# Register loads of the vector engine behind the edge stage of a graph network: one load of 16 for two groups

## The chip, the cores and the metric

One core of a Trainium2 chip runs the kernel. The metric is the device time of one execution in microseconds (us), a median of repeated executions. The engines are called PE (matrix), DVE (vector), ACT (scalar), POOL and SP (the DMA issuer).

## The reference

Two layers over a graph of 12,500 nodes with 32 features and 200,000 edges, sorted by `dst`; each node has a residual.

```python
def layer0(x, past, future, edge_attr):           # past = src, future = dst
    x_p, x_f = x[past], x[future]
    fwd = concat([x_f, x_p, edge_attr], axis=1)   # 32 + 32 + 16
    bwd = concat([x_p, x_f, edge_attr], axis=1)
    flow = mlp(concat([fwd, bwd], axis=0), Wf1, bf1, Wf2, bf2)
    total = segment_sum(flow, concat([future, past]), n_nodes)
    return mlp(total, Wn1, bn1, Wn2, bn2)

h = relu(layernorm(x)); x = x + layer0(h, src, dst, edge_attr_16)
h = relu(layernorm(x)); x = x + segment_sum(h[dst], src, n_nodes)
```

## The kernel before

Nodes are held in blocks of 128, edges in tiles of 128. The sum of the first layer, `acc`, has 65 values a node for 98 blocks and stays in SBUF.

*The edge stage* goes over 104 windows of 16 tiles. For each tile it computes the hidden layer of both directions, adds the part that belongs to `dst` to `acc`, and scatters the other part as a record of 67 values into the DRAM tensor `records`, sorted by the block of `src`.

*The sums by source* read these records back, in 124 windows (`NS`) of 16 slots each. SP loads one window of 536 KB at a time into one of two places in `srec`. Four slots (`U`) make a group, four groups (`SG`) a window. For a group, DVE writes four one-hot matrices (`record_one_hot`, into `e_oh`, two buffers in turn), PE multiplies each with the records of its slot into a bank of `e_bank` (`sum_records`, two banks in turn), and DVE adds the four results to four blocks of `acc` (`add_step`). Which tile of `srec` a slot reads and which block of `acc` it is added to is known only at run time. It stands as integers in rows of a schedule on one partition each, and each engine loads what it needs into registers of its instruction stream, four at a time, with `four`:

```python
slot_row = sched[0:1, :]
tile_row = sched[32:33, 0:J]
blk = [sched[64:65, :], sched[96:97, 0:J]]
window = sched[32:33, J:J + NS]
keep_at = sched[96:97, J:J + NS]
```

The number in front is the partition: DVE takes the tiles from partition 0 and the blocks from partition 64. `tile_row` and `keep_at` are read by ACT, `slot_row` by PE too. The profile shows such a load as TENSOR_LOAD at L359, or at the line of a single `value_load` (L777, L1077); work of an engine's instruction stream has a q behind the engine.

The first 80 of the 124 windows are summed between the edges, one window for each edge window from the 24th on. The other 44 remain behind them; this stretch is called the tail here. There DVE runs a loop over windows with four steps each (`sum_step(s, m)`). Step n does three things: it loads the tiles of group n + 1 and the blocks of group n - 1; it waits until PE has summed group n - 1 (`ssum_ready`); and then it alternates four times between adding a result of group n - 1 and writing a one-hot of group n + 1. PE sums group n in the meantime. An add waits for the add before it (`dve_s`), as two slots can have the same block. In the last step of a window DVE waits for the next window's records (`ld_srec`). The last window is written out with constants in place of the loop's index.

SP issues the load of window s when PE has finished window s - 2 and ACT has copied two columns out of that window (`keep_columns`, L781 and L782).

*Behind the tail* come the node layers, the second layer norm and the sums over neighbours, in which POOL gathers rows and PE and DVE sum them.

The order of the work on each engine is as written; semaphores alone tie the engines. The schedule's rows are computed once by `source_schedule`, behind the first edge window.

Of the kernel before, what the change touches and what calls it, by code (L numbers as in the profile page):

```python
# [28 lines left out]
I32 = mybir.dt.int32  # L29
# [6 lines left out]
NB = -(-N // P)  # L36
U = 4
# [4 lines left out]
NI = -(-(-(-E // P) + NB) // W)  # L42
# [4 lines left out]
ACC = HID + 1  # L47
# [6 lines left out]
SG = 4  # L54
SWIN = SG * U
# [6 lines left out]
NS = sum(CW)  # L62
J2 = NS * SWIN
REC_AT = tuple(FIRST[c] + c * SWIN for c in range(K))
RT = REC_AT[-1] + CHUNKS[-1] + SWIN
SR = 2
DS0 = 2 * U
I0 = 24
SW = 4
TW = -(-(-(-E // P)) // W)  # L70
RING = 16
RG = 8 * W
NTW = TW
NT = TW * W
# [41 lines left out]
def build(nc, x, sd, tiles_in, ea, wdst_in, wsrc_in, wf2e_in, wn1_in, bn1_in, wn2_in, bn2_in, out):  # L116
    with ExitStack() as ctx:
# [62 lines left out]
        cmb_dst = rest[0:H3, 0:2 * U * P].rearrange("p (k u n) -> p k u n", k=2, u=U)  # L180
        assert RG * H3 // 2 <= 2 * LN_
        acc = sb("acc", [P, NBP, ACC])
        acc_flat = acc[:, :, :].rearrange("p b c -> p (b c)")
        jrow = sb("jrow", [NB, J2])[:, :]
        qsel = jrow[96:97, 0:NI * R].bitcast(I32)
        tile_of_slot = jrow[0:1, :].bitcast(I32)

        KT = NT + SWIN
        at_ = 2 * U * P
# [61 lines left out]
# [3 lines that stand above are left out]
# [28 lines left out]
        assert RG * H3 // 2 + U * P <= 2 * LN_  # L282
        h2g = ring_flat[:, LN_:LN_ + RING * W * D].rearrange("p (t f) -> p t f", f=D)
        assert LN_ + RING * W * D <= RG * P - 2 * KT
        bn2b = sb("bn2b", [P, D])
# [45 lines left out]
        pool_tick, act_tick, pe_tick, dve_tick = sem("pool_tick"), sem("act_tick"), sem("pe_tick"), sem("dve_tick")  # L331
        dve_d = sem("dve_d")
        ld_srec, kept = sem("ld_srec"), sem("kept")
        soh_ready, ssum_ready, dve_s = sem("soh_ready"), sem("ssum_ready"), sem("dve_s")
# [16 lines left out]
        e_bank = [pb[6], pb[7]]  # L351
# [228 lines left out]
        def _(pool):  # L580
# [91 lines left out]
            def slots_done(w):  # L672
# [3 lines left out]
                return min(CS[c] + t - FIRST[c] + NB - 1, J2 - 1) // U + 1  # L676
            assert RING % SW == 0 and RING & (RING - 1) == 0 and NB + 2 * W <= RING * W
            for w in range(TW):
                if w >= RING:
                    pool.wait_ge(nsum_ready, slots_done(w - RING))  # L680
                for t in range(w * W, w * W + W):
# [413 lines left out]
        def _(dve):  # L1095
            own = Chain(dve, dve_own)
# [161 lines left out]
            def source_schedule():  # L1258

                dve.wait_ge(src_n_ready, 1)  # L1260
                own.step(nc.vector.tensor_copy(edge_col[:, 0:2, :], pb[7][0:NB, 464:464 + 2 * K].rearrange("p (m c) -> p m c", c=K)))
                tile_ranges(K).then_inc(src_tiles_ready, 1)
                dve.wait_ge(src_tiles_ready, 1)
                slack_of(K, 1.0)
                dve.wait_ge(src_tend_ready, 1)
                own.step(nc.vector.tensor_copy(tend[:, :], pb[7][0:NB, 464 + 2 * K:464 + 3 * K]))
                for c in range(K):
                    cols = slice(CS[c], CS[c] + CW[c] * SWIN)
                    ins = nc.vector.tensor_scalar(ge_src[:, cols], jrow[:, cols], float(-CS[c]), tend[:, c:c + 1], ALU.add, ALU.is_ge)
                ins.then_inc(src_ge_ready, 1)  # L1270
                for n, (c, at, n_cols) in enumerate(BLOCKS):
                    dve.wait_ge(src_sched_ps, n + 1)
                    nc.vector.tensor_copy(e0s[:, at:at + n_cols], pb[7][0:1, 0:n_cols]).then_inc(src_sched_read, 1)
                dve.wait_ge(src_sched_read, len(BLOCKS))
                dve.wait_ge(src_base_copied, len(BLOCKS))
                own.link(nc.vector.tensor_scalar(blk[0], base_row[0][0:1, :], 1.0 / P, None, ALU.mult))
                own.step(nc.vector.tensor_tensor(e0s, e0s, jrow[0:1, :], ALU.add))
                for c in range(K):
                    cols = slice(CS[c], CS[c] + CW[c] * SWIN)
                    own.link(nc.vector.tensor_scalar(e0s[:, cols], e0s[:, cols], float(REC_AT[c] - CS[c]), float(REC_AT[c] + CHUNKS[c]), ALU.add, ALU.min))  # L1280
                own.wait()
                steps = e0s.rearrange("p (s j) -> p s j", j=SWIN)
                own.link(nc.vector.tensor_copy(window, steps[:, :, 0]))
                own.link(nc.vector.tensor_tensor(window_f, steps[:, :, 0], repeat_off[:, :], ALU.subtract))
                for c in range(K):
                    cols, wins = slice(CS[c], CS[c] + CW[c] * SWIN), slice(CS[c] // SWIN, CS[c] // SWIN + CW[c])
                    own.link(nc.vector.tensor_scalar(keep_at[:, wins], steps[:, wins, 0], float(-c * SWIN), None, ALU.add))
                    own.link(nc.vector.tensor_scalar(tile_of_slot[:, cols], e0s[:, cols], float(-c * SWIN), None, ALU.add))
                own.wait()
                own.link(nc.vector.tensor_tensor(slot_row.rearrange("p (s j) -> p s j", j=SWIN), steps, bcast(window_f, SWIN), ALU.subtract))  # L1290
                own.step(nc.vector.tensor_scalar(need[:, :], tile_of_slot.rearrange("p (s j) -> p s j", j=SWIN)[:, :, SWIN - 1], 4, None, ALU.arith_shift_right))
                own.step(nc.vector.tensor_scalar(window_f, need[:, :], 1.0, None, ALU.add))
                own.step(nc.vector.tensor_copy(need[:, :], window_f))
                entry, sums_ = jrow[32:33, 0:J], jrow[64:65, 0:NI * R]
                own.step(nc.vector.tensor_scalar(entry, tile_row, float(FIRST[1]), None, ALU.is_ge))
                for c in range(2, K):
                    own.step(nc.vector.scalar_tensor_tensor(entry, tile_row, float(FIRST[c]), entry, op0=ALU.is_ge, op1=ALU.add))
                own.step(nc.vector.reduce_sum(sums_, entry.rearrange("p (v u) -> p v u", u=U), axis=AX))
                own.step(nc.vector.tensor_scalar(qsel, sums_, float(NB), None, ALU.mult))
                dve.sem_inc(qsel_ready, 1)  # L1300
                dve.sem_inc(src_sched_done, 1)

            chain = Chain(dve, dve_d)
            q = pb[4][:, 0:(U + 1) * NB].rearrange("p (u b) -> p u b", b=NB)
# [35 lines left out]
            def add_step(dst, at, src, width, u):  # L1341

                to = dst[:, bass.ds(at[u], 1), :].rearrange("p a c -> p (a c)")
                return nc.vector.tensor_tensor(to, to, src[:, u * width:(u + 1) * width], ALU.add)  # L1344
# [40 lines left out]
            def record_one_hot(s, m, at, u):  # L1385

                col = bass.ds((s * SG + m) * U + u, 1)
                ins = nc.vector.tensor_scalar(e_oh[m % 2][:, u, :], iota128[:, :], base_row[0][:, col], srec[:, bass.ds(at[u], 1), HID + 1], ALU.add, ALU.is_equal)  # L1388
                if u == U - 1:
                    ins.then_inc(soh_ready, 1)  # L1390

            def sum_step(s, m, adds=True, ahead=True, behind=None):

                n = s * SG + m
                s1, m1 = (s, m + 1) if m < SG - 1 else (s + 1, 0)
                at1 = four(dve, slot_row, (s1 * SG + m1) * U, SR * SWIN - 1) if ahead else None
                if ahead and m1 == 0:
                    dve.wait_ge(ld_srec, 16 * (s1 + 1))
                    dve.sem_inc(dve_tick, 1)  # L1400
                if adds:
                    at = four(dve, blk[0], (n - 1) * U, NB)
                    if behind is not None:
                        dve.wait_ge(acc_done, behind)
                        dve.sem_inc(dve_tick, 1)
                    dve.wait_ge(ssum_ready, n)
                    dve.sem_inc(dve_tick, 1)
                for u in range(U):
                    if adds:
                        dve.wait_ge(dve_s, DS0 + (n - 1) * U + u)  # L1410
                        ins = add_step(acc, at, e_bank[(m - 1) % 2], ACC, u)
                        ins.then_inc(dve_s, 1)
                    if ahead:
                        record_one_hot(s1, m1, at1, u)

            assert U == 4
            per = R * (8 + 3 + 3)

# [26 lines left out]
            with dve.Fori(I0 + 1, NI - 1) as i:  # L1445
                edges(i, False, False, i - I0)
            edges(NI - 1, False, True, NI - 1 - I0)
            with dve.Fori(NI - I0, NS - 1) as s:
                for m in range(SG):
                    sum_step(s, m)  # L1450
            for m in range(SG):
                sum_step(NS - 1, m, ahead=m < SG - 1)
            at0 = four(dve, blk[0], (NS * SG - 1) * U, NB)
            dve.wait_ge(ssum_ready, NS * SG)
            for u in range(U):
# [127 lines left out]
```

## Time and profile before

| | |
|---|---|
| median of 3 runs | 9514.41 us (9514.26 to 9524.01) |
| the profiled execution's own time | 9511.99 us |
| its span, first to last instruction | 9510.4 us |
| mean granted PE clock | 0.577 |
| opening, with the schedules | 0 to 240 us |
| edge stage with 80 source windows | 240 to 6109 us |
| tail: 44 source windows | 6109 to 6727 us |
| node layers, layer norm | 6727 to 6800 us |
| sums over neighbours | 6800 to 9510 us |

The stages are stretches of the one profiled execution, cut where an engine's work changes its line. Times in the timeline count from its first instruction. An instruction's idle time is that of its engine just before it; "issue" as its cause says that the engine waited for nothing that the profile shows. Register loads, address steps and waits of the instruction stream are not counted as busy.

### The profile page before, as it was taken

To read this page: it belongs to the slowest core of one execution; us is meant where nothing else is said; L and a number is where in the kernel's file an instruction comes from. 1 tells how busy PE (TensorE), PEld (TensorE's weight loads), DVE (VectorE), ACT (ScalarE), POOL (GpSimd) and SP (SyncE) were. 2 spreads that over 40 slices of the span, in tenths; PEclk is the share of its full clock that TensorE was granted. 3 is DMA by queue.
4 is the path that set the end of the run, shared out by engine and by line. 5 is a ranking of instruction groups with operands and counts; after the bars stand their busy time and mean duration, and the time that the engine had idled before them with its cause. 6 is when DMAs were issued, how large, how long until landed. Compare 5 with 4: busy or idle time off the path is not lost. (4 is left out here: it accounts for less than half of the span.)

```text
span 9510.4 us, 144628 instructions
## 1 busy us (share of the span) xinstructions
PE 5308.6 (56%) x26387; PEld 4698.4 (49%) x26388; DVE 3969.1 (42%) x17426; ACT 1490.2 (16%) x4983; POOL 4686.4 (49%) x4832
## 2 busy tenths in 40 slices
PE   2666666666666666667666667755403433433435
PEld 2555555555555555566555556655303433433335
DVE  5333334444444444444444445655403333333334
ACT  1222222222222222222222222200100000000000
POOL 2555555555555555555555554200275466466561
PEclk8555565666666665665666666655655555555555
DMA  4000001111111111111111111111100000000000
GB/s 122 20 20 20 19 19 28 27 27 27 27 27 27 27 27 27 27 27 27 26 27 27 26 27 28 31 39 39 21 13 9 8 12 11 8 12 11 9 11 9
DMA packets 512339, 231.50 MB, mean 24 GB/s; under 512 B 409038, under 2 KB 486829, under 8 KB 511430
## 3 DMA queue, kind: packets, MB, share of 16 engines
q0 software_dynamic: 153824, 119.45, 6.5%
q1 hardware_dynamic: 357782, 93.26, 4.9%
q10 hardware_dynamic: 624, 17.76, 0.5%
q14 instruction: 93, 0.76, 0.0%
q8 instruction: 16, 0.26, 0.0%
HBM read 168.33 MB, written 81.31 MB: 26 GB/s over the span
## 5 line engine op out<-in xcount | busy, mean ns | idle before, releaser
L650 POOL DMA_INDIRECT records<-rec,pos x1664 | 1660.3, 998 | 2344.4 <-DVE pos L1359 1763.9
L682 POOL DMA_INDIRECT ring<-h_rows,ring x1568 | 1495.8, 954 | 1713.3 <-DMA h_rows<-ring 714.4
L640 POOL DMA_INDIRECT ring<-h_rows,sidx x1568 | 1519.5, 969 | 514.3 <-issue 477.4
L1344 DVE TENSOR_TENSOR acc<-acc,bank 128x65 f32 x3648 | 803.1, 220 | 1729.9 <-issue 882.1
L947 PE MATMUL bank<-wdst,ring 96*128 96x128 f32 x3328 | 1090.3, 431 | 347.9 <-ACT ring L743 327.7
L923 PE MATMUL bank<-oht,h 128*96 128x128 bf16 x1664 | 288.6, 319 | 1544.6 <-ACT oht L734 1453.8
L947 PEld LDWEIGHTS bank<-wdst,ring 96*128 96x128 f32 x3328 | 896.1, 329 | 361.4 <-issue 361.3
L948 PE MATMUL bank<-wsrc,cmb 113*128 113x128 f32 x3328 | 1038.9, 415 | 0.0
L1087 PE MATMUL bank<-ring,oht 128*128 x1984 | 474.6, 403 | 980.9 <-DVE oht L1507 651.1
L923 PEld LDWEIGHTS bank<-oht,h 128*96 x1664 | 216.5, 155 | 1619.5 <-issue 1614.4
L1344 DVE TENSOR_TENSOR xs<-xs,bank 128x32 f32 x1984 | 369.6, 186 | 1548.2 <-issue 1059.8
L1087 PEld LDWEIGHTS bank<-ring,oht 128*128 128x128 f32 x1984 | 442.2, 328 | 1013.2 <-issue 1013.2
L1087 PE MATMUL bank<-ring,ohd 128*128 x1984 | 474.5, 403 | 772.4 <-issue 508.3
L948 PEld LDWEIGHTS bank<-wsrc,cmb 113*128 113x128 f32 x3328 | 896.9, 329 | 0.0
L1353 DVE TENSOR_TENSOR prod<-bank,q_row 128x392 f32<-128x392 f32 x416 | 235.3, 566 | 1509.8 <-remote 1467.0
L1087 PEld LDWEIGHTS bank<-ring,ohd 128*128 128x128 f32 x1984 | 441.9, 327 | 805.0 <-issue 805.0
L980 PE MATMUL bank<-rf,ohd 128*128 128x65 f32 x3328 | 770.7, 407 | 2.0 <-issue 0.2
L980 PEld LDWEIGHTS bank<-rf,ohd 128*128 128x128 f32 x3328 | 709.7, 315 | 43.5 <-issue 1.4
L754 ACT ACTIVATE rf<-bank 128x256 f32<-128x256 f32 x416 | 159.4, 383 | 3440.8 <-remote 2783.7
L990 PE MATMUL bank<-ring 128*128 x1984 | 479.8, 420 | 152.6 <-DVE ring L1388 149.3
L990 PE MATMUL bank<-ring,oht 128*128 x1984 | 472.8, 414 | 138.3 <-DVE oht L1388 135.5
L990 PEld LDWEIGHTS bank<-ring 128*128 128x128 f32 x1984 | 448.4, 330 | 170.8 <-issue 170.1
(235 smaller groups left out, 7569.6 us busy)
## 6 DMA issues: line engine op xcount, KB each, us to landing
ring<-records SPq DMA_DIRECT2D x124, 536.0 KB
cmb<-by_d_ea SPq DMA_DIRECT2D x1664, 8.0 KB
records<-rec,pos POOLq DMA_INDIRECT x1664
ring<-h_rows,sidx POOLq DMA_INDIRECT x1568
ring<-h_rows,ring POOLq DMA_INDIRECT x1568
by_d_ea<-in_ea ACTq DMA_DIRECT2D x8, 1579.0 KB, 18.0
h_rows<-h SPq DMA_DIRECT2D x1, 2496.0 KB, 18.7
records<-tail_rec SPq DMA_DIRECT2D x4, 536.0 KB
```

The lines of the kernel that those rows point to most:

```text
L640: nc.gpsimd.indirect_dma_start(out=hring[:, m * W + r * U + u, :], out_offset=None, in_=h3_rows, in_offset=bass.IndirectOffsetOnAxis(ap=si ...
L650: nc.gpsimd.indirect_dma_start(out=records, out_offset=bass.IndirectOffsetOnAxis(ap=pos[:, r, u:u + 1].bitcast(U32), axis=0), in_=rec[:, r ...
L682: nc.gpsimd.indirect_dma_start(out=h2g[:, t % (RING * W), :], out_offset=None, in_=h2_rows, in_offset=bass.IndirectOffsetOnAxis(ap=dst_til ...
L754: nc.scalar.activation(rf[:, :, 0:HID], pre[:, :, 0:HID], ACT.Relu)
L923: ins = nc.tensor.matmul(pb[1][0:H3, u * P:(u + 1) * P], h3[:, bass.ds(at[u], 1), :].rearrange("p a c -> p (a c)"), oht_h[:, r % 2, u, :], ...
L947: nc.tensor.matmul(p, cmb_dst[:, r % 2, u, :], wdst[:, :], start=True, stop=False)
L948: ins = nc.tensor.matmul(p, cmb[:, r, u, :], wsrc[:, :], start=False, stop=True)
L980: ins = nc.tensor.matmul(pb[3][:, u * ACC:(u + 1) * ACC], ohd[:, r % 2, u, :], rf[:, u, :], start=True, stop=True)
L990: ins = nc.tensor.matmul(e_bank[m % 2][:, u * ACC:(u + 1) * ACC], e_oh[m % 2][:, u, :], srec[:, bass.ds(at[u], 1), 0:ACC].rearrange("p a c ...
L1087: ins = nc.tensor.matmul(s_bank[r][:, u * D:(u + 1) * D], s_oh[r][:, u, :], h2g[:, bass.ds(at[u] % (RING * W), 1), :].rearrange("p a f -> ...
L1344: return nc.vector.tensor_tensor(to, to, src[:, u * width:(u + 1) * width], ALU.add)
L1353: placed = chain.link(nc.vector.tensor_tensor(prod[:, :, :], q[:, 0:U, :], bcast_mid(q_row[:, r % 2, :], U), ALU.add))
```

## The change

The source schedule gets one more row, `tail_plan`, on partition 32 of `jrow` (whose first use is over by then). For each pair of groups of the tail it holds 16 integers in the order of use: the tiles of four and four slots, and the blocks of four and four. Two copies of 1 x 696 integers fill it from `slot_row` and `blk[0]`, behind the semaphore `qsel_ready`. In the tail, DVE loads these 16 into registers at once ahead of each pair of groups (`planned`) in place of two loads of four for each group; the steps of the pair (`tail_step`) have the same waits, adds and one-hots as before. A pair is the groups 1 and 2 of a window, or its group 3 and the next window's group 0; so the first group of the tail is taken out of the loop, and the last one stays as it was. There are 87 pairs, 86 of them in the loop of 43 windows.

```diff
+TAIL = NI - I0
+PAIRS = (NS - TAIL) * SG // 2 - 1
...
+        tail_plan = jrow[32:33, 0:PAIRS * 4 * U].bitcast(I32)
...
                 dve.sem_inc(qsel_ready, 1)
+                plan, n0 = tail_plan.rearrange("p (q k e) -> p q k e", k=2, e=2 * U), TAIL * SG * U
+                own.link(nc.vector.tensor_copy(plan[:, :, 0, :], slot_row[:, n0 + 2 * U:n0 + 2 * U + PAIRS * 2 * U].rearrange("p (q e) -> p q e", e=2 * U)))
+                own.step(nc.vector.tensor_copy(plan[:, :, 1, :], blk[0][:, n0:n0 + PAIRS * 2 * U].rearrange("p (q e) -> p q e", e=2 * U)))
                 dve.sem_inc(src_sched_done, 1)
...
+            def planned(q):
...
+                vals = nc.values_load_multi_w_load_instructions(
+                    tail_plan[0:1, bass.ds(q * (4 * U), 4 * U)], engines=[dve.engine], min_val=0, max_val=NB,
+                    skip_runtime_bounds_check_because="the schedule clamps it to this range")[1]
+                slots = [nc.s_assert_within(v, 0, SR * SWIN - 1, skip_runtime_bounds_check_because="a slot's tile is one of the two windows loaded") for v in vals[0:2 * U]]
+                return slots, vals[2 * U:4 * U]
+
+            def tail_step(s, m, at, at1):
...
+                n = s * SG + m
+                s1, m1 = (s, m + 1) if m < SG - 1 else (s + 1, 0)
+                if at1 and m1 == 0:
+                    dve.wait_ge(ld_srec, 16 * (s1 + 1))
+                    dve.sem_inc(dve_tick, 1)
+                dve.wait_ge(ssum_ready, n)
+                dve.sem_inc(dve_tick, 1)
+                for u in range(U):
+                    dve.wait_ge(dve_s, DS0 + (n - 1) * U + u)
+                    add_step(acc, at, e_bank[(m - 1) % 2], ACC, u).then_inc(dve_s, 1)
+                    if at1:
+                        record_one_hot(s1, m1, at1, u)
+
+            def tail_pairs(s, last):
...
+                for k in range(SG // 2 - last):
+                    slots, blocks = planned((s - TAIL) * (SG // 2) + k)
+                    tail_step(s, 2 * k + 1, blocks[0:U], slots[0:U])
+                    s1, m1 = (s, 2 * k + 2) if k < SG // 2 - 1 else (s + 1, 0)
+                    tail_step(s1, m1, blocks[U:2 * U], slots[U:2 * U])
...
-            with dve.Fori(NI - I0, NS - 1) as s:
-                for m in range(SG):
-                    sum_step(s, m)
-            for m in range(SG):
-                sum_step(NS - 1, m, ahead=m < SG - 1)
+            sum_step(TAIL, 0)
+            with dve.Fori(TAIL, NS - 1) as s:
+                tail_pairs(s, False)
+            tail_pairs(NS - 1, True)
+            sum_step(NS - 1, SG - 1, ahead=False)
```

## Rows read from the trace of the kernel before

**Rows 1.** The page, part 1: busy us, share of the span and instructions of each engine.

```profile
PE 5308.6 (56%) x26387; PEld 4698.4 (49%) x26388; DVE 3969.1 (42%) x17426; ACT 1490.2 (16%) x4983; POOL 4686.4 (49%) x4832
```

**Rows 2.** Busy time by stage: start:end, length, busy us of each engine, clock, DMA.

```profile
240.00:6109.00 5869.00, 3882.68 (x20256) 3407.90 (x20254) 2566.18 (x11590) 1417.41 (x4771) 3129.40 (x3184) 0.60 0.12 26
6109.00:6727.00 618.00, 345.85 (x1408) 313.55 (x1408) 345.99 (x1416) 15.49 (x88) 0.00 (x0) 0.50 0.18 38
...
6800.00:9510.40 2710.40, 948.88 (x3968) 883.96 (x3968) 882.92 (x3970) 0.00 (x0) 1495.79 (x1568) 0.50 0.07 11
```

**Rows 3.** DVE by groups, tail loop: busy us, mean ns, idle before it.

```profile
L1344 DVE TENSOR_TENSOR acc<-acc,bank 128x65 f32 x688 | 149.8, 218 | 260.5 <-issue 260.5
L1388 DVE TENSOR_SCALAR oht<-iota,wide,ring 128x128 f32<-128x128 f32 x344 | 119.1, 346 | 2.1
```

**Rows 4.** Timeline of one tail window: start us, us, what, idle before it.

```profile
6299.68 0.35 DVE L1388 TENSOR_SCALAR ring<-iota,wide,ring 128x128 f32<-128x128 f32 x1
6299.94 0.22 DVE L1344 TENSOR_TENSOR acc<-acc,bank 128x65 f32 x1
6300.14 0.35 DVE L1388 TENSOR_SCALAR ring<-iota,wide,ring 128x128 f32<-128x128 f32 x1
...
6300.79 1.96 PE L990 MATMUL bank<-ring 128*128 x8 [1.44 <-DVE ring L1388]
6301.87 0.22 DVE L1344 TENSOR_TENSOR acc<-acc,bank 128x65 f32 x1 [1.38 <-issue]
...
6303.52 0.35 DVE L1388 TENSOR_SCALAR oht<-iota,wide,ring 128x128 f32<-128x128 f32 x1
...
6304.16 1.97 PE L990 MATMUL bank<-ring,oht 128*128 x8 [1.41 <-DVE oht L1388]
6305.46 0.22 DVE L1344 TENSOR_TENSOR acc<-acc,bank 128x65 f32 x1 [1.60 <-issue]
...
6306.76 0.39 SPq L441 DMA_DIRECT2D ring<-records  x1
...
6307.11 0.35 DVE L1388 TENSOR_SCALAR ring<-iota,wide,ring 128x128 f32<-128x128 f32 x1
...
6309.14 0.22 DVE L1344 TENSOR_TENSOR acc<-acc,bank 128x65 f32 x1 [1.68 <-issue]
...
6310.78 0.34 DVE L1388 TENSOR_SCALAR oht<-iota,wide,ring 128x128 f32<-128x128 f32 x1
...
6311.98 0.22 ACT L781 COPY ring<-ring  x1 [13.59 <-issue]
...
6312.52 0.23 DVE L1344 TENSOR_TENSOR acc<-acc,bank 128x65 f32 x1 [1.40 <-issue]
```

**Rows 5.** Register loads of four in the tail: duration ns min/median/max.

```profile
L359 DVEq TENSOR_LOAD <-sched x172: 554/559/568, 6300.3 to 6599.3; - x172
...
L359 PEldq TENSOR_LOAD <-sched x86: 329/331/345, 6301.4 to 6599.9; - x86
```

**Rows 6.** The same loads in the tail's last 3 us.

```profile
L359 DVEq TENSOR_LOAD <-sched x2: 347/348/350, 6723.0 to 6724.8; - x2
```

**Rows 7.** ACT's loads of one register: in the tail, then in the edge stage.

```profile
L777 ACTq TENSOR_LOAD <-sched x21: 274/278/288, 6311.1 to 6591.9; - x21
...
L777 ACTq TENSOR_LOAD <-sched x74: 458/463/469, 1710.9 to 5968.3; - x74
```

**Rows 8.** ACT's loads of four registers in the edge stage.

```profile
L359 ACTq TENSOR_LOAD <-sched x88: 305/308/315, 305.8 to 1498.7; - x88
```

**Rows 9.** PE's loads of one register in the last stage.

```profile
L1077 PEldq TENSOR_LOAD <-need x120: 308/312/692, 6859.1 to 9447.7; - x120
```

**Rows 10.** Timeline of DVE at the end of the source schedule.

```profile
229.72 0.21 DVE L1293 CAST need<-ring 1x124 int32<-1x124 f32 x1
229.97 1.02 DVE L1295 TENSOR_SCALAR jrow<-sched 1x1664 f32<-1x1664 int32 x1
...
243.44 0.57 DVE L1353 TENSOR_TENSOR prod<-bank,q_row 128x392 f32<-128x392 f32 x1 [6.31 <-PE bank L967]
```

More of the change, by code:

```diff
@@ L186, in build @@
         tile_of_slot = jrow[0:1, :].bitcast(I32)
+        tail_plan = jrow[32:33, 0:PAIRS * 4 * U].bitcast(I32)
+        assert SG % 2 == 0 and PAIRS * 4 * U <= J2
         KT = NT + SWIN
```

## The prediction

> **What bounds the kernel now.** I read the busy shares first [rows 1]: no engine is near its span (PE 56%, VectorE, called DVE here, 42%, POOL 49%), so no share names the bound, and the table by stage has to [rows 2]. The stage that the change rewrites is the tail, from the last edge window at 6109 us to 6727 us. POOL does nothing in it, ACT 15 us, the DMA engines are busy 18% of it, and DVE and PE each 346 us of 618. The other two long stages are not touched by the diff, except for two copies in the opening.
>
> The view by groups of DVE's loop in the tail [rows 3] covers 688 adds, which is 172 groups of four, 43 windows. In 603.6 us (6112.5 to 6716.1) that is 3.51 us a group. 260.5 us are idle before the add, 1.51 us a group, and all of it is put down to "issue": nothing that the profile shows was waited for. The timeline [rows 4] says the same of one window. The last one-hot starts at 6300.14 and the next group's first add only at 6301.87, 1.73 us later, though inside a group an add follows a one-hot after 0.26 us (6299.68 to 6299.94). The other three links of that window take 1.94, 2.03 and 1.74 us (6303.52 to 6305.46, 6307.11 to 6309.14, 6310.78 to 6312.52); the group itself, first add to last one-hot, 1.64. PE is not what is waited for: its eight passes of 6300.79 last 1.96 us and are done at 6302.75, and DVE adds that result only at 6305.46. PE in turn waits for DVE's one-hots. So DVE's own instruction stream sets the pace, and what lies in the links is its register loads: 172 of them in 300 us, 86 groups, two per group, 0.559 us each [rows 5]. The chain of waits on the page covers only the last stretch of the kernel and says nothing of the tail.
>
> **The change, part by part.**
>
> Removed: a pair of groups now issues four loads of four registers, each with its address step. Without them a link would be between the 0.26 us inside a group and 0.36 (one more semaphore wait and a counter step); I take 0.32. Two loads are then 1.73 - 0.32 = 1.41 us, one load with its address step and dispatch 0.705. The second group of a pair loses two, the first loses one of its two and keeps the other as the new load: 3 x 0.705 = 2.115 us a pair at an unchanged price of the load that stays. The wait for the record window and the branch (the 1.94 and 2.03 links) stay as they are, once a window each.
>
> The load that stays has 16 registers instead of 4. No row shows one of 16. From below: 0.35 us, since two late loads of four took 347 and 350 ns [rows 6]. From above: four times the usual one, 2.24 us. Where between depends on what a load's time is made of. By register it is little: ACT takes 278 ns for one register [rows 7] and 308 for four [rows 8], PE 312 for one [rows 9] and 331 for four [rows 5], which is 6 to 10 ns a register. What makes the large step looks like the place read. In the tail ACT reads one value over and over from partition 96 in 278 ns; in the edge stage the same load, there after a load from partition 32, takes 463 [rows 7]. DVE's tail loads go to and fro between partitions 0 and 64 and take 559; the two short ones at the end both read partition 64 after partition 64. I read it as a price of about 0.2 us for a load on the other half of the partitions than that engine's load before. The new row lies at partition 32 and nothing else is loaded in the loop, so the load should be of the short kind: 0.35 plus 12 x 6 to 10 ns, with some allowance 0.48 us. That is 0.08 us below the 0.559 which it replaces.
>
> A pair so saves 2.115 + 0.08 = 2.195 us. There are 43 windows of two pairs in the loop and one pair in the last window: 87 x 2.195 = 191 us. The one group that is moved out of the loop saves tenths and is left out.
>
> What was behind the links and is next late: PE. A group's result is added two steps after its one-hots start. From the first add to the last one-hot 1.64 us, the one-hot 0.35, to PE's first pass 0.30 (6300.49 to 6300.79), PE 1.97, and 0.15 to 0.30 for the wait and DVE's next add: two groups can't go below 4.4 to 4.6 us. The new pair is 7.02 - 2.195 = 4.82 us. It stays above, by 0.2 to 0.4. PE's clock was 0.50, the lower of its two levels (1.2 GHz), all through the tail [rows 2]; at the higher one this bound falls and the sum stays.
>
> The window's transfer: SP issues it when PE has finished the window before last, at 6306.76, and ACT copies from it at 6311.98 [rows 4], so from PE's end at 6306.13 it is in SBUF within 5.9 us. DVE asks for it three groups after PE's end, now 10.5 us and then 7.2. It stays hidden with 1.3 us to spare; every microsecond beyond that would cost up to 43.
>
> A rule of the skill speaks on the load. The Trainium skill, DMA: Bandwidth & Descriptors, section "Latency and other measured facts", puts a floor of about 600 ns under a tensor_load. By it the loads of before could not have been 559 and 348 ns, so the trace differs; an estimate with 0.60 us for the new one would be 87 x (2.115 - 0.04) = 181 us saved, 9334 us.
>
> Added: two copies of 1 x 696 integers on one partition at the end of the source schedule. By the nearest rows [rows 10] each costs between 0.21 us (124 elements) and 1.02 (1664), together at most 2.1. They come after the semaphore that PE waits for, and DVE then sat idle 6.31 us until 243.44, so they are hidden; uncovered they would cost those 2 us once. SP's wait for the schedule lies 23 edge windows later. The two last loads, alone in the final groups, stay; the first now follows one from partition 32: 0.2 us once.
>
> The sum, against the profiled execution's own time of 9512.0 us (span 9510.4): 9512.0 - 191 = 9321. The median shown is 2.4 us above that execution, so the forecast is 9514.4 - 191 = 9323 us.
>
> Its own range: a load of 0.35 adds 11 us and a bare link of 0.26 adds 87 x 0.09 = 8, so 9304 at the fast end. A load of 0.75 us (33 ns a register beyond the short kind) gives 9347. Its own range is 9303 to 9348.
>
> **The rivals.**
>
> *The load costs by the register.* With 348 / 4 = 87 ns each, 16 cost 1.39 us, 0.83 more than now, and the saving is 87 x (2.115 - 0.83) = 112 us, 9403 us. With 559 / 4 = 140 ns each 2.24 us, saving 38 us, 9476 us. For it: no DVE row shows other than four registers. Against it: the small steps from one to four on ACT and PE.
>
> *PE becomes the bound.* If PE's part of a pair were 5.0 us and not 4.4 to 4.6 (its own load and wait falling into the path once it has no idle time), the saving is 87 x 2.02 = 176 us, 9339 us. For it: the margin is 0.2 us. Against it: PE loads its registers while its passes still run.
>
> *The load comes as four loads of four.* Then only their address steps and the dispatch between go: at 0.6 us each back to back, 2.4 for 2.82, the saving is 0.4 us a pair, 9480 us; if all four are short, 0.39 us each, 1.26 us a pair, 9405 us. Against it: the diff asks for one, and DVE's loads of four are one instruction each.
>
> *The other side.* If a register cost more than (0.559 + 2.115) / 16 = 167 ns, the new load would be dearer than the four it replaces with all their dispatch. At 200 ns it takes 3.2 us and each pair loses 0.53 us: 46 us more, 9560 us. The loads of four deny it, 559 and 348 where this would be 800. The Trainium skill, Runtime: NRT & Kernel Launch, section "Instruction fetch mechanics", gives about 200 ns a register even in bulk; it says so of loads from HBM, and these read SBUF, where the rows are below it.
>
> **How the numbers follow.** Forecast 0.78 (9303 to 9348). PE as the bound 0.06. By the register 0.09. Four loads 0.03. Slower 0.02. The last 0.02 is for no change: something not seen here, such as the window's transfer, takes back what the links give. The first two together, 0.84, end by 9348; I widen to 9300 and 9372 for what lies between them and the dear load. A measurement of this kernel tells 0.2% (19 us) from no change; all cases but the last two are beyond it, so faster 0.95, same 0.02, slower 0.03.
>
> **What the profile after would show.** DVE's loads in the tail number one per two groups. Their median is near 0.48 us; above 0.75 the step on the load was wrong, and near 1.4 the first rival holds. The idle time before the first add falls from 1.4 to nearly nothing in every second group and to about 0.6 us or a little more in the others. It is still put down to issue; put down to PE, the second rival holds. The loop's 43 windows take 9.65 us each, the tail some 427 us, and the stages before and after keep their lengths within a few us. I would be wrong most likely through the load, of which no row shows the new size.

## The result and the profile after

The changed kernel takes 9401.0 us (9393.7 to 9408.7, 6 runs) where the kernel before takes 9519.2 (9511.5 to 9527.0, 6 runs) on the same chip: ratio 0.9876 [0.9863, 0.9889], 118 us faster. The forecast was 191 us, and the time lies outside the range of 9300 to 9372.

The stages of the changed kernel, as in [rows 2] (start:end, length, busy us of PE, PE's weight loads, DVE, ACT and POOL, granted clock, DMA share, GB/s):

```profile
240.00:6119.00 5879.00, 3886.52 (x20252) 3412.27 (x20251) 2567.89 (x11590) 1415.51 (x4771) 3129.39 (x3184) 0.60 0.12 25
6119.00:6624.00 505.00, 345.58 (x1409) 313.48 (x1409) 346.76 (x1417) 15.49 (x88) 0.00 (x0) 0.50 0.23 47
...
6697.00:9409.40 2712.40, 947.57 (x3968) 883.44 (x3968) 877.67 (x3970) 0.00 (x0) 1493.36 (x1568) 0.50 0.07 11
```

The tail is 505 us long, 113 less than before, with the same work in it (PE and DVE 346 us each) at the same clock of 0.50. The stage behind it has kept its length (2712.4 for 2710.4). The edge stage was 10 us longer in this execution; DVE's last computation of positions for the edges starts at 6104 us here, at 6094 before, and at 6093, 6098 and 6108 in three other kernels with the same edge stage, so that is its spread. 113 less 10 and 2 is the 101 us by which the two profiled spans differ.

DVE by groups in the tail loop, as in [rows 3] (busy us, mean ns, idle before it):

```profile
L1351 DVE TENSOR_TENSOR acc<-acc,bank 128x65 f32 x676 | 147.1, 218 | 137.6 <-issue 136.9
L1395 DVE TENSOR_SCALAR oht<-iota,wide,ring 128x128 f32<-128x128 f32 x340 | 117.7, 346 | 7.2 <-issue 0.3
```

260.5 us idle before the add have become 137.6 (this view holds 676 of the loop's 688 adds), nearly all of it "issue" and not PE. One window of the changed kernel's timeline, as in [rows 4], shows where they are:

```profile
6301.08 0.35 DVE L1395 TENSOR_SCALAR oht<-iota,wide,ring 128x128 f32<-128x128 f32 x1
6302.88 0.23 DVE L1351 TENSOR_TENSOR acc<-acc,bank 128x65 f32 x1 [1.45 <-issue]
...
6304.56 0.35 DVE L1395 TENSOR_SCALAR ring<-iota,wide,ring 128x128 f32<-128x128 f32 x1
6304.93 0.22 DVE L1351 TENSOR_TENSOR acc<-acc,bank 128x65 f32 x1
...
6306.67 0.34 DVE L1395 TENSOR_SCALAR oht<-iota,wide,ring 128x128 f32<-128x128 f32 x1
6308.83 0.22 DVE L1351 TENSOR_TENSOR acc<-acc,bank 128x65 f32 x1 [1.81 <-issue]
...
6310.50 0.35 DVE L1395 TENSOR_SCALAR ring<-iota,wide,ring 128x128 f32<-128x128 f32 x1
6310.85 0.22 DVE L1351 TENSOR_TENSOR acc<-acc,bank 128x65 f32 x1
```

Every second link is bare: 0.37 and 0.35 us from the last one-hot to the next add. The other two still take 1.80 and 2.16. What is in them is one load each. All of the changed kernel's plan loads in 300 us, as in [rows 5] (duration ns min/median/max):

```profile
L1426 DVEq TENSOR_LOAD <-jrow x53: 1096/1101/1103, 6301.2 to 6598.2; - x53
```

1.101 us, where the forecast had 0.48. The two copies that fill the plan lie where [rows 10] left room; DVE then waits 5.09 us for PE:

```profile
236.46 0.87 DVE L1306 COPY jrow<-sched 1x696 int32<-1x696 int32 x1 [0.15 <-DVE jrow L1303]
237.36 0.87 DVE L1307 COPY jrow<-sched 1x696 int32<-1x696 int32 x1
243.31 0.57 DVE L1360 TENSOR_TENSOR prod<-bank,q_row 128x392 f32<-128x392 f32 x1 [5.09 <-PE bank L971]
```

In the tables below a *step* is from the first add of a group to its last one-hot, a *link* from there to the next first add; they are medians over the loop's windows, each a sum or a difference of start times in the trace. The links stand in the order of a window's groups. The loop's branch lies in the last link before and in the first one of the changed kernel.

| us | four steps | four links | window |
|---|---|---|---|
| before | 6.59 | 1.74, 1.73, 1.95, 2.03 | 14.04 |
| changed | 6.76 | 2.16, 0.35, 1.79, 0.36 | 11.42 |

43 windows times 2.61 us are 112 us, which is the whole difference of the tail.

### The profile page after: what moved, and what is told of

The parts are those of the page before. It is cut to its first block and busy times, and to the rows that moved or that the text cites. A ratio compares the mean times of both kernels' runs of the same rounds, so it can differ in the third digit from the quotient of the medians.

```text
span 9409.4 us, 144197 instructions
## 1 busy us (share of the span) xinstructions
PE 5312.1 (56%) x26387; PEld 4702.7 (50%) x26388; DVE 3967.4 (42%) x17428; ACT 1488.4 (16%) x4983; POOL 4682.8 (50%) x4832
```

## The experiments

Eleven kernels ran, on three chips. The second chip (the live price list, the first run of the changed kernel with its rows on one half, the load of 32 and the three semaphore steps) ran the kernel before at 9602 us, where the others had 9514 and 9525; so kernels are compared by their ratios to the kernel before on their own chip.

**A price list of loads, first form** (changed kernel, with loads of 1 to 32 registers at the end of each tail window whose values nothing used).

> The changed kernel with fourteen more register loads on DVE at the end of each window of the tail's loop, and five on ACT in its tail loop; their values are not used, so the result is the same. On DVE from partition 32, where the load of 16 reads too: 1, 2, 4, 8, 12, 16, 24 and 32 registers, then 4 and 8 from an offset of one and three words; then 4, 4 and 16 from partition 64; then 16 from partition 32. Theory 1 (a price by register): the load of 16 took 1.10 us, and 0.35 was seen for four, so 62 ns a register: 4 cost 0.35, 8 0.60, 12 0.85, 16 1.10, 24 1.60, 32 2.10, 2 0.22 and 1 0.16 us. Theory 2 (a fixed price up to some width, then steps): 1, 2 and 4 cost nearly the same, about 0.3 to 0.35 us, as ACT's and PE's loads of one and four did, and the steps come between 4 and 16. Theory 3 (the half): the first load from partition 64 costs about 0.21 us more than the second, and the last 16 from partition 32 costs 1.31 instead of 1.10; if the half is no cause, both of a kind are equal. An offset that costs would show in the loads at one and three words. On ACT 1, 4, 8 and 16 registers: by theory 1 with its 10 ns from one to four, 0.28, 0.31, 0.35, 0.43 us; if ACT is like DVE, 16 cost about 0.8 us more than four. The kernel's time rises by about 11 us a window, 43 times, near 470 us.

The trace has none of these loads, while those of the live list below, whose registers are used, are all there. So a load whose registers nobody reads seems to be left out of the program. The kernel is a repeat of the changed one: 9421.3 us, one run, a window of 11.42 us.

**One load of eight per group.** The changed kernel, the plan row laid by groups, with

```diff
-                    tail_plan[0:1, bass.ds(q * (4 * U), 4 * U)], engines=[dve.engine], ...
+                    tail_plan[0:1, bass.ds(q * (2 * U), 2 * U)], engines=[dve.engine], ...
...
-                    slots, blocks = planned((s - TAIL) * (SG // 2) + k)
+                    slots, blocks = planned((s - TAIL) * SG + 2 * k)
...
+                    slots, blocks = planned((s - TAIL) * SG + 2 * k + 1)
```

> One load of 8 registers for each group of the tail in place of one of 16 for two groups; the plan row is laid by groups, the rest is the changed kernel. If registers cost 62 ns each beyond a base of 0.10, a load of 8 takes 0.60 us, a pair pays 1.20 and one more dispatch (0.15) against 1.10: 0.25 us a pair slower than the changed kernel, 21 us over 87 pairs, so about 9422. If instead 16 is dear by a width that 8 stays under, a load of 8 takes 0.35 to 0.40 us, a pair pays 0.9 to 0.95, and it comes out 15 us faster than the changed kernel, about 9385.

Ratio 0.9907 [0.9891, 0.9924]. Its loads in 300 us of the tail:

```profile
L1426 DVEq TENSOR_LOAD <-jrow x100: 594/596/601, 6201.9 to 6497.1; - x100
```

Eight registers cost 0.596 us. Two such loads are 1.19 us, about the one of 16 (1.10): the second group's load is paid in its own link, and the window is 11.94 us for 11.42, most of it the two more dispatches and address steps. The ratio is 0.3% above the changed kernel's, and the two intervals don't meet.

**Two loads of four per group, both from the plan row:**

```diff
+                slots = four(dve, tail_plan, q * (2 * U), SR * SWIN - 1)
+                blocks = four(dve, tail_plan, q * (2 * U) + U, NB)
```

> The tail as before the change, two loads of four registers for each group, but both from the plan row on partition 32, so that no load follows one from the other half of the partitions. Theory 3 (the half costs 0.21 us): each load takes 0.35 instead of 0.559 us, 4 x 0.21 = 0.84 us a pair, 73 us less than before the change, 0.992 of it. If the half is no cause, the loads stay at 0.56 us and the time is that of the kernel before within 0.1%.

Ratio 0.9959 [0.9945, 0.9973].

```profile
L363 DVEq TENSOR_LOAD <-jrow x186: 339/342/473, 6201.0 to 6498.8; - x186
```

Loads of four take 0.342 us once they all read partition 32, where 0 and 64 in turn took 0.559 [rows 5]. The window is 12.92 us, 1.12 less than before, though as many loads are issued in it.

**The kernel before with DVE's rows on one half.** Its tiles are read from a copy on partition 96, the blocks stay on 64, and the tiles that DVE reads behind the tail move from partition 0 to 64; nothing is joined:

```diff
-        qsel = jrow[96:97, 0:NI * R].bitcast(I32)
-        tile_of_slot = jrow[0:1, :].bitcast(I32)
+        qsel = jrow[32:33, 0:NI * R].bitcast(I32)
+        tile_of_slot = jrow[64:65, :].bitcast(I32)
+        dve_slots = jrow[96:97, :].bitcast(I32)
...
+                own.step(nc.vector.tensor_copy(dve_slots, slot_row))
...
-                at1 = four(dve, slot_row, (s1 * SG + m1) * U, SR * SWIN - 1) if ahead else None
+                at1 = four(dve, dve_slots, (s1 * SG + m1) * U, SR * SWIN - 1) if ahead else None
```

> The kernel before the change with every row that DVE loads registers from on partitions 64 and 96: a copy of the slots' tiles for DVE alone on 96, the tiles of the neighbours' stage on 64 in place of 0, and PE's chunk row on 32 in place of 96. Theory 3: all of DVE's loads of four take 0.35 instead of 0.56 us. In the tail 73 us less as in the run beside it. In the neighbours' stage 2 x 0.21 us for each of 496 groups, 208 us where DVE sets the pace; POOL's gathers are busy 1496 of its 2710 us and overlap with part of it, so I expect 60 to 150 us there. In the edge stage two of three loads a group get shorter, 0.42 us for each of 320 groups; hidden if DVE is not late there, else up to 134 us. In all 9514 less 130 to 250. If the half is no cause: no change.

Ratio 0.9873 [0.9856, 0.9889]: as much as the change brings.

```profile
L360 DVEq TENSOR_LOAD <-jrow x95: 340/344/424, 6199.9 to 6497.8; - x95
...
L360 DVEq TENSOR_LOAD <-sched x95: 339/340/346, 6200.5 to 6498.2; - x95
```

DVE's loads still alternate between two rows, now 96 and 64, and are short: the half of the partitions makes the price, not the other row. The window is 12.69 us, 1.35 less, which gives 58 us in 43 windows. The window's eight loads together got 1.68 us shorter. Three of the four links are 0.42 us shorter, the one with the loop's branch only 0.06: of what it lost, 0.14 us is a longer gap behind the branch (below), and some 0.2 us stays unexplained. Another 60 us come from the stage behind the tail (2723.6 us from the last tail add to the end, 2783.3 before), where DVE's loads go to and fro between the halves as well.

**The price list, live** (changed kernel; at the end of each tail window 13 loads by DVE and 5 by ACT, each followed by a copy of one element at the index loaded last, which makes its registers used; the copies go to places that are not needed).

> The price list again, now with each loaded value used: the last register of a load is the address of a one-element copy behind it, on DVE and on ACT; the output is the reference's. The runs before gave DVE loads from one half of 0.34 us for 4 registers, 0.596 for 8 and 1.10 for 16, which is 63 ns a register. Theory 1 (every register costs, the first ones too): 12 take 0.85, 24 1.60, 2 0.22 and 1 0.15 us. Theory 2 (up to four are at one price): 1, 2 and 4 all take about 0.34 us. The half: of the loads from partition 64 the first of four takes 0.21 us more than the second; 16 again from the same half 1.10, and the next 16 from partition 32 1.31. On ACT one and four differed by 30 ns: theory 2 has 4 at 0.31, 8 and 16 dearer by about 50 ns a register (DVE's 63 at a faster stream), 0.5 and 0.9 us; if the 10 ns from one to four go on, 0.35 and 0.43 us. The time itself is not of interest: 13 loads and copies a window on DVE add some 15 us to each of 43 windows.

Its own time (10084 us, one run) tells nothing; the durations do. DVE's loads from partition 32 with 12, 16 and 24 registers, then four that begin one integer behind a multiple of four and eight that begin three behind, then from partition 64 four, four again, and 16:

```profile
L1509 DVEq TENSOR_LOAD <-jrow x1: 843/843/843, 6300.4 to 6300.4; - x1
L1509 DVEq TENSOR_LOAD <-jrow x1: 1096/1096/1096, 6301.4 to 6301.4; - x1
L1509 DVEq TENSOR_LOAD <-jrow x1: 1600/1600/1600, 6302.7 to 6302.7; - x1
L1509 DVEq TENSOR_LOAD <-jrow x1: 974/974/974, 6304.4 to 6304.4; - x1
L1509 DVEq TENSOR_LOAD <-jrow x1: 1852/1852/1852, 6305.5 to 6305.5; - x1
L1509 DVEq TENSOR_LOAD <-sched x1: 575/575/575, 6307.5 to 6307.5; - x1
L1509 DVEq TENSOR_LOAD <-sched x1: 351/351/351, 6308.3 to 6308.3; - x1
L1509 DVEq TENSOR_LOAD <-sched x1: 1098/1098/1098, 6308.8 to 6308.8; - x1
```

The small ones of the next window, 1, 2, 4 and 8 registers from partition 32:

```profile
L1509 DVEq TENSOR_LOAD <-jrow x1: 318/318/318, 6323.1 to 6323.1; - x1
L1509 DVEq TENSOR_LOAD <-jrow x1: 544/544/544, 6323.6 to 6323.6; - x1
L1509 DVEq TENSOR_LOAD <-jrow x1: 353/353/353, 6324.3 to 6324.3; - x1
L1509 DVEq TENSOR_LOAD <-jrow x1: 603/603/603, 6324.8 to 6324.8; - x1
```

**The changed kernel with DVE's other rows on one half too** (the edit of the kernel before, above, made to the changed kernel).

> The changed kernel, with the rows of the edge stage and of the neighbours' stage that DVE loads from on the upper half of the partitions as in the run of the kernel before; the plan row stays on partition 32 and PE's chunk row too. The tail is the changed one, 11.43 us a window. The neighbours' stage should be 60 us shorter, as it was there (2724 against 2786 us). If both gains add up: 9514 x 0.9876 less 60, about 9337, ratio 0.981. If the neighbours' gain had come from elsewhere: 9400.

> The changed kernel with all rows that the vector engine reads in the edge stage and in the neighbours' stage on one half of the partitions, again, on the chip of the two others of this job: ratio 0.982 as before (0.9805 to 0.9832), about 60 us below the changed kernel, and a stage behind the tail of 2740 us or a little less, where the changed kernel has 2785. Rival (the gain there was of that chip alone): 0.988.

Ratio 0.9818 [0.9805, 0.9832] on the second chip and 0.9813 [0.9799, 0.9826] on the third. The window is 11.42 us in both, as in the changed kernel, whose loop has no other row to read. From the last tail add to the end it is 2718.4 us (third chip) against 2785.6, and on the second chip 2739.4 against 2805.6 in the changed kernel with three semaphore steps, 66 us less. The same loads of four there, in the changed kernel (first two lines) and in this one:

```profile
L363 DVEq TENSOR_LOAD <-sched x53: 561/567/709, 7499.6 to 7798.1; - x53
L363 DVEq TENSOR_LOAD <-jrow x53: 4/558/701, 7500.3 to 7798.8; - x53
```

```profile
L364 DVEq TENSOR_LOAD <-sched x54: 4/347/709, 7500.0 to 7799.4; - x54
L364 DVEq TENSOR_LOAD <-jrow x54: 2/343/707, 7500.1 to 7799.9; - x54
```

**One load of 32 per window**, on top of that kernel:

```diff
-                    slots, blocks = planned((s - TAIL) * (SG // 2) + k)
+                slots, blocks = planned(s - TAIL)
...
-                    tail_plan[0:1, bass.ds(q * (4 * U), 4 * U)], ...
+                    tail_plan[0:1, bass.ds(q * (2 * SWIN), 2 * SWIN)], ...
```

> As e6, with one load of 32 registers for each window of the tail in place of two of 16; the last window has loads of four again. By 63 ns a register it takes 2.11 us and saves one dispatch with its base: 2 x (1.10 + 0.145) - 2.11 - 0.145 = 0.24 us a window, 10 us less than e6, 9327. If registers beyond 16 come cheaper or the steps get longer with more of them live, it shows in the row of the load (2.11) and in the steps (1.65 to 1.75 us).

Ratio 0.9828 [0.9814, 0.9841], no gain, where 0.24 us a window was expected; the window is 11.50 us for 11.42.

```profile
L1428 DVEq TENSOR_LOAD <-jrow x35: 2098/2107/2133, 6207.2 to 6598.6; - x35
```

The load takes 2.107 us, 353 + 7 x 250 = 2103. The links are 3.09, 0.34, 0.94 and 0.36 us, and the groups and timeline of its tail name another releaser than in the other kernels here:

```profile
L1353 DVE TENSOR_TENSOR acc<-acc,bank 128x65 f32 x637 | 139.2, 218 | 143.8 <-PE bank L995 123.8 <-DMA ring<-records 11.5 <-issue 6.1
```

```profile
6301.85 0.22 DVE L1353 TENSOR_TENSOR acc<-acc,bank 128x65 f32 x1 [2.74 <-PE bank L995]
...
6304.17 1.97 PE L995 MATMUL bank<-ring 128*128 x8 [2.79 <-DVE ring L1397]
...
6306.46 0.22 DVE L1353 TENSOR_TENSOR acc<-acc,bank 128x65 f32 x1 [0.59 <-PE bank L995]
```

Most of the 123.8 us is not PE's, though the view says so. The 2.74 us hold the load of 2.107. PE's pass for a later group happens to end just before such a load does, and the view names what came last. The next load of this window starts at 6310.80; the result that the step behind it adds is of the pass that started at 6308.80 and was done by 6310.76. The 11.5 us are one single wait, which the same kernel with loads of 16 has too. PE's own are the 0.59 us, once in each window: after the load two groups come with a bare link between them, and the third then waits for PE's pass of 6304.17. From the first add at 6301.85 to the one at 6306.46 it is 4.61 us, the floor of two groups that the prediction put at 4.4 to 4.6. So the floor of the second rival exists. It lies 1.1 us below the 5.7 us that a pair takes in the changed kernel, but where bare links follow each other it is reached: this link is 0.94 us, and some 0.55 would be left of the changed kernel's 1.79 without its load and the load's step. That is more than the one dispatch saved.

**Three semaphore steps ahead of the tail loop**, which move its instructions by three places in the changed kernel. In the sequence of DVE's stream instructions the gap after the loop's taken branch is 253 ns in the changed kernel and 111 before.

> The changed kernel with three semaphore increments of DVE ahead of the tail's loop, so that the loop's code lies three instructions later. In the changed kernel the gap between the taken branch and the next instruction was 253 ns, in the kernel before 111, and the first step of a window took 1.75 us where its like took 1.64. If that hangs on where the code lies, one or both move; if it hangs on what the loop holds, they stay at 253 ns and 1.75 us. The time moves by 10 us at most.

The gap is 253 ns again, and the first of the four steps takes 1.750 us, as in the changed kernel (1.747; 1.637 before) (9479.8 us, one run; the kernel before at 9601.9). A shift of three instructions doesn't change it; why it grew stays open. The longer gap is 6 us of the tail.

**The plan row one integer later.** The same number of loads of the same size in the same order:

```diff
-        tail_plan = jrow[32:33, 0:PAIRS * 4 * U].bitcast(I32)
+        tail_plan = jrow[32:33, 1:1 + PAIRS * 4 * U].bitcast(I32)
```

> The changed kernel with one edit: the plan row starts one integer later, so that none of its loads of 16 begins at a multiple of four integers; everything else, the number of loads and their order too, is the same. Theory (a load of four neighbouring integers that begins at a multiple of four is one read, any other integer is a read of its own of about 0.22 us): a load of 16 takes 0.32 + 15 x 0.22 = 3.6 us in place of 1.10, so each of 87 pairs is 2.5 us longer, about 218 us in all, some 100 us slower than the kernel before, ratio near 1.010, and the median of the plan's loads is 3.6 us. Rival (the price is by the number of registers, wherever they begin, 0.06 to 0.09 us each): the load stays at 1.10 us and the ratio at 0.988.

Ratio 1.0115 [1.0099, 1.0130]: with its row moved by one integer the change makes the kernel slower.

```profile
L1426 DVEq TENSOR_LOAD <-jrow x37: 3602/3606/3608, 6297.3 to 6593.2; - x37
```

318 + 15 x 219 = 3603. The window grows by 5.01 us, which is 2 x (3.606 - 1.101), and the kernel by 0.0239 x 9520 = 228 us for 218 worked out from the load. So the stream's load is on the path with all of its length, and its price is set by where it begins. Here too the aligned fours inside the load don't help: all 16 are single reads.

**Eight at once in the stage of neighbours.** The changed kernel, and in that stage blocks and tiles of a group side by side on one row, made by ten more copies in the source schedule:

```diff
-                    to = four(dve, blk[0], n * U, NB)
-                    at = four(dve, tile_of_slot, (n + AHEAD) * U, NT) if more else None
+                        vals = nc.values_load_multi_w_load_instructions(
+                            near_plan[g // SG][0:1, bass.ds(i * (2 * SG * U) + g % SG * (2 * U), 2 * U)], engines=[dve.engine], ...
```

> The changed kernel with one load of eight per group in the neighbours' stage, blocks and tiles side by side on one row, in place of two loads of four from two halves; edge stage as in the changed kernel. By the price list a group there has 0.60 + 0.14 us of loads instead of 2 x (0.56 + 0.14), 0.66 us less; with both loads on one half it was 2 x (0.34 + 0.14), 0.44 less, and that gave 62 us. Theory (in that stage the vector engine's instruction stream sets the pace): some 60 to 90 us off the changed kernel, ratio 0.979 to 0.982. Rival (POOL's gathers are the bound there once the loads are short): no better than the other arrangement, 0.982 to 0.983, and the stage stays at 2725 to 2740 us.

Ratio 0.9806 [0.9792, 0.9819], 9331.8 us, the fastest of all by its median, but not told apart from the arrangement on one half (0.9813). The load has a median of 596 ns there. With 0.145 us of address step and dispatch for each load that is 0.74 us a group for 0.97 with two short ones, 0.23 us less in each of 496 groups or 114 us if all of it lay on the path, yet from the last tail add to the end it is 2713.3 us, only 5 less than 2718.4. The adds of this stage, in the changed kernel, with the rows on one half (third chip, then second), and here:

```profile
L1351 DVE TENSOR_TENSOR xs<-xs,bank 128x32 f32 x1984 | 368.3, 186 | 1558.5 <-issue 1129.3
```

```profile
L1353 DVE TENSOR_TENSOR xs<-xs,bank 128x32 f32 x1984 | 367.4, 185 | 1427.7 <-issue 777.1
```

```profile
L1353 DVE TENSOR_TENSOR xs<-xs,bank 128x32 f32 x1984 | 369.5, 186 | 1444.6 <-issue 1089.0
```

```profile
L1362 DVE TENSOR_TENSOR xs<-xs,bank 128x32 f32 x1984 | 366.9, 185 | 1279.8 <-issue 707.7
```

The share put to "issue" can't be compared here: the two executions of the kernel with its rows on one half have 777 and 1089 us of it. The whole idle time can. Before the adds it falls by 131 and then by 148 us, but most of it comes back before the one-hots. Before both together it is 1822, 1743 and 1739 us, 79 and then 4 less, as the spans fall by 67 and 5. So the load on one half took something off this stage's path, and the joined load only moved idle time. Whether POOL's gathers or PE sets the pace there was not taken apart.

## Why the prediction was wrong

The step that failed is "The load that stays has 16 registers instead of 4", sized at "0.35 plus 12 x 6 to 10 ns", 0.48 us. It measures 1.101. The 6 to 10 ns were read from one against four registers on ACT and PE [rows 5, 7 to 9]. The list shows what these rows really hold: one integer and four aligned ones are both a single read (318 and 353 ns on DVE), so the difference between them says nothing of the second read, which costs 250 ns. The rows could not tell 6 ns a register from 250 ns for four. The bounds of the term held it (0.35 to 2.24 us), but the range of the forecast took only 0.75 from it. With 1.101 the sum is 87 x (2.115 - 1.101 + 0.559) = 137 us, 9378 us.

Point by point:

- *DVE's instruction stream sets the pace, through its loads:* right. Longer loads (3.6 us) lengthened each window by exactly their difference. Shorter ones (on one half) shortened it by 1.12 and 1.35 us, where the loads got 1.63 and 1.68 us shorter.
- *Three blocks of 0.705 us removed per pair:* nearly right. The bare links are 0.35 and 0.36 us where 0.32 was taken, and the four steps together grew from 6.59 to 6.76. Not seen was the longer gap after the branch, 0.14 us a window. The window is 1.77 us above the 9.65 foretold: 2 x (1.101 - 0.48) = 1.24 of the load, 0.17 of the steps, 0.14 of the branch, and 0.22 of the bare links and the rest. Everything but the load is 0.53 us, in 43 windows 23 us. Of the 137 us that the sum gives with the measured load 114 are left; the tail got 113 shorter, and the runs say 118, within their interval of some 12 either way. Of the 0.17 of the steps 0.11 are the first one, and its cause is as open as that of the gap behind the branch.
- *0.2 us for a load on the other half:* right in kind and size. All of DVE's rows on one side bring 0.344 for 0.559 us, and that is worth as much as the change.
- *PE stays just below being the bound:* right that it is not waited for. Of the 137.6 us idle before the loop's adds 136.9 are issue. The margin was not 0.2 to 0.4 us, as the pair takes 5.71 us and not 4.82. The floor itself was right: with one load of 32 it shows in one link of four, at 4.61 us.
- *The window's transfer stays hidden, the copies cost nothing, the other stages stay:* right.

Of the rivals *the load costs by the register* came nearest, 9403 us for 9401, at a chance of 0.09. Its price, though, was 87 ns each and 1.39 us; measured are 63 ns from the fourth register on and 1.10 us. The 0.29 us that it took too much, 25 us in 87 pairs, stand against the 23 us of links and steps that neither counted, so that it came within 2 us is luck. *Four loads of four* is denied: there is one load. *The other side* needed over 167 ns a register; with the row one integer later each takes 225 ns and the kernel is 1.15% slower than before the change. The Trainium skill, Runtime: NRT & Kernel Launch, section "Instruction fetch mechanics", says about 200 ns a register for loads from HBM; these loads read SBUF, and single reads cost 219 ns there, aligned fours 63 ns a register. The floor of about 600 ns that the Trainium skill, DMA: Bandwidth & Descriptors, section "Latency and other measured facts", puts under a tensor_load differs from the price list, where one register takes 279 to 318 ns and four 321 to 353.

## What to carry to other kernels

Two sizes that lie within one unit of a hidden grain give no slope: before a price is carried from four to 16, find a row for the second unit, or keep the whole range between the bounds. In a loop that waits for "issue", count the instruction stream's loads, put what one engine reads on one half of the partitions, and let each load begin at a multiple of four integers and take a multiple of four. Here the first of these alone gave as much as the joined load, both together 1.9%, and one load of a whole window nothing more, since the groups without a load between them then wait for PE.

## What the runs showed of the hardware

- The gap after the tail loop's taken branch on DVE was 111 ns in the loop before and 253 in the changed one and in the kernel before with its rows moved. That isn't explained.
- In the views, a wait that holds a register load can bear another engine's name, when that engine's semaphore moved during the load: 2.74 us put to PE were a load of 2.107.
